# Block-diagonal products on TensorE: four 64x64 quadrants and two-bank PSUM instructions in place of 128x128 products

### Which function is being tuned?

```python
# x: (1, 16, 1024, 1024) float32 as (channel m, row t, column s); two layers in sequence, each:
wI = w + eye(16)
ret = einsum('BGMTS,GMN->BGNTS', x, wI)
hq = einsum('BGMTS,BTGIM->BGITS', x, qw1)              # rank I = 2, factors per row t
ret = ret + einsum('BGITS,BTGIM->BGMTS', hq, qw2)
hk = einsum('BGMTS,BSGIM->BGITS', x, kw1)              # the same per column s
ret = ret + einsum('BGITS,BSGIM->BGMTS', hk, kw2)
ret = ret + x * qdd.transpose(0, 2, 3, 1)[:, :, :, :, None]    # diagonal per row
ret = ret + x * kdd.transpose(0, 2, 3, 1)[:, :, :, None, :]    # diagonal per column
```

### What does the change do?

TensorE works on four 64x64 quadrants. Quadrant (i, j) multiplies partition half i with column half j and writes partition half j of bank i of a pair of banks. PSUM becomes three pairs for the fills and one pair in which TensorE makes blocks. The products write PSUM with strides, so that one instruction of ScalarE or VectorE takes 1,024 elements of both banks, with contiguous runs. The core's rows go in two parts of 64, and fills of different steps are interleaved (`FILL_ORDER`). Column weights of both layers stay in SBUF for both parts. Row blocks are made compact, once per layer, and copied out to all groups by a product with a selection matrix; column blocks come from products of masked factors, and VectorE adds the diagonal. Each batch of weights now takes 4 spreads, shared between ScalarE and VectorE.

```diff
-QUADRANT = 32
+HALF = 64
...
-NEAR = BANK // ROWS
-BANKS_EACH = ROWS // NEAR
+NEAR = BANK // HALF
+FILLS = PART_ROWS // NEAR
+FILL_PAIRS = 3
+MAKE_BANK = 2 * FILL_PAIRS
+SECOND_BANK = MAKE_BANK - 2
+QUADRANTS = ((0, 0), (1, 1), (0, 1), (1, 0))
...
+FILL_ORDER = (
+    [("rows0", 0, n) for n in range(FILLS)]
+    + [("columns0", 0, 0), ("columns0", 0, 1)]
+    + [f for n in range(2, FILLS) for f in (("columns0", 0, n), ("columns1", 0, n - 2))]
+    + [f for n in range(2) for f in (("columns1", 0, FILLS - 2 + n), ("rows1", 0, n))]
+    + [f for n in range(2, FILLS) for f in (("rows1", 0, n), ("rows0", 1, n - 2))]
+    + [f for n in range(2) for f in (("rows0", 1, FILLS - 2 + n), ("columns0", 1, n))]
+    + [f for n in range(2, FILLS) for f in (("columns0", 1, n), ("columns1", 1, n - 2))]
+    + [f for n in range(2) for f in (("columns1", 1, FILLS - 2 + n), ("rows1", 1, n))]
+    + [("rows1", 1, n) for n in range(2, FILLS)])
...
-        PS = [ctx.enter_context(nc.psum_tensor(f"PS{b}", [P, BANK], f32)) for b in range(BANKS)]
+        PS = ctx.enter_context(nc.psum_tensor("PS", [P, BANKS, BANK], f32))
...
+        def banks_of(fill):
+            return 2 * (FILL_ORDER.index(fill) % FILL_PAIRS)
...
+        def row_operands(batch, banks, group):
+            first = copy_banks(batch)
+            src = PS[:, first + banks.start:first + banks.stop, 0:ROW_BATCH // 2 * CH].rearrange(
+                "q h (t n) -> q h t n", n=CH)
+            dst = WR[:, ROW_WEIGHTS.index(batch) % ROW_SLOTS, :, CH * group:CH * (group + 1)].rearrange(
+                "q (h t) n -> q h t n", h=2)
+            return dst[:, banks], src
...
+        def rows_of(first):
+            return PS[:, first:first + 2].rearrange("q i (a s c) -> q i a (s c)", a=CHUNK2, c=PAIR)
+        def columns_of(first):
+            return PS[:, first:first + 2].rearrange("q i (a s c) -> q i a (s c)", s=NEAR, c=PAIR)
...
+                def load_row_right(layer):
+                    for h in range(2):
+                        sp.dma_start(RR[HALF * h:HALF * (h + 1), layer].rearrange("q i t n -> q (i t n)"),
+                                     row_right[layer, h].unsqueeze(0).broadcast_to(
+                                         [CH, ROW_BATCHES, RANK * CH * CH])).then_inc(row_right_loaded[layer], DMA)
...
+                    nc.gpsimd.tensor_tensor(SL[:, nth % 2].rearrange("q k (g n) -> q k g n", n=CH),
+                                            F[:, layer, 0, piece].unsqueeze(2).broadcast_to(shape),
+                                            mask[:, :].unsqueeze(1).unsqueeze(3).broadcast_to(shape), ALU.mult
+                                            ).then_inc(factors_laid, 1)
+                    shape = [P, 2 * NEAR8, NEAR, CH]
+                    nc.gpsimd.tensor_tensor(SR[:, nth % 2].rearrange("q k (v n) -> q k v n", n=CH),
+                                            F[:, layer, 1, piece].unsqueeze(2).broadcast_to(shape),
+                                            near8[:, :].unsqueeze(1).unsqueeze(3).broadcast_to(shape), ALU.mult
+                                            ).then_inc(factors_laid, 1)
...
+                def spread(step, nth):
+                    batch = (step, nth)
+                    wait_blocks(act, batch)
+                    for group in range(GROUPS_HALF - ACT_SPREADS[batch], GROUPS_HALF):
+                        dst, src = (column_operands(batch, group) if step in ("columns0", "columns1") else
+                                    row_operands(batch, slice(int(batch in SHARED_ROWS), 2), group))
+                        nc.scalar.activation(dst, src, ACT.Copy, scale=mask[:, group:group + 1]
+                                             ).then_inc(act_spread, 1)
...
+                    if step == "rows0":
+                        nc.scalar.activation(y_rows(n), rows_of(first), ACT.Copy).then_inc(act_done, 1)
+                    else:
+                        nc.scalar.activation(x_columns(part, n), columns_of(first), ACT.Copy).then_inc(act_done, 1)
...
+                def make_rows(layer):
+                    shape = [P, CH, CH]
+                    left = [RL[:, layer, i].unsqueeze(2).broadcast_to(shape) for i in range(FACTORS)]
+                    right = [RR[:, layer, i] for i in range(RANK)]
+                    wi = WI[:, layer].unsqueeze(1).broadcast_to(shape)
+                    diagonal = nc.vector.tensor_tensor(base[:, :, :], left[RANK],
+                                                       delta_rows[:, :].unsqueeze(1).broadcast_to(shape), ALU.mult)
+                    dve.wait_ge(row_right_loaded[layer], 2 * DMA)
+                    products = [nc.vector.tensor_tensor(right[i], left[i], right[i], ALU.mult) for i in range(RANK)]
+                    chained(diagonal, *products)
+                    chained(nc.vector.tensor_tensor(base[:, :, :], base[:, :, :], wi, ALU.add),
+                            nc.vector.tensor_tensor(right[0], right[0], right[1], ALU.add))
+                    nc.vector.tensor_tensor(right[0], right[0], base[:, :, :], ALU.add).then_inc(rows_made, 1)
...
+                    nc.vector.tensor_tensor(blocks, PS[:, MAKE_BANK:MAKE_BANK + 2], blocks, ALU.add
+                                            ).then_inc(summed, 1)
...
+                    if step == "columns0":
+                        dst, src = y_columns(n), columns_of(first)
+                    else:
+                        dst, src = x_rows(part, n), rows_of(first)
+                    nc.vector.tensor_tensor(dst, src, dst, ALU.add).then_inc(dve_done, 1)
...
+                for n in range(FILLS):
+                    add("columns0", 0, n)
+                    if n == 1:
+                        add_diagonal("columns0", 1)
+                        spread("columns0", 2)
+                    if n == 3:
+                        add_diagonal("columns1", 1)
+                        spread("columns1", 2)
+                    if n == 4:
+                        spread("columns0", 3)
+                    if n == 6:
+                        spread("rows1", 0)
+                        spread("columns1", 3)
...
-                    for v in range(NEAR):
-                        dst, src = PS[group % BANKS][:, ROWS * v:ROWS * (v + 1)], moving(NEAR * nth + v)
-                        if len(src.shape) == 3:
-                            dst = dst.rearrange("q (a c) -> q a c", c=PAIR)
-                        last = nc.tensor.matmul(dst, W[:, batch % WEIGHT_SLOTS, within + v].rearrange("q p n -> q (p n)"),
-                                                src, start=True, stop=True)
                     for v in range(NEAR):
+                        row = NEAR * n + v
+                        for i, j in QUADRANTS:
+                            source, at = (X[:, PART_PAIRS * part + row // PAIR, j, :, row % PAIR]
+                                          if step == "rows0" else Y[:, j, row // PAIR, :, row % PAIR]), HALF * i
+                            dst = PS[HALF * j:HALF * (j + 1), first + i].rearrange("q (a s c) -> q a s c", a=CHUNK2,
+                                                                                   c=PAIR)
+                            last = nc.tensor.matmul(dst[:, v // PAIR, :, v % PAIR],
+                                                    weights[at:at + HALF, row % ROW_BATCH], source[at:at + HALF],
+                                                    start=True, stop=True)
                     last.then_inc(full, 1)
...
+                    weights = W0 if step == "columns0" else W1
+                    first = banks_of(fill)
+                    for v in range(NEAR):
+                        col = NEAR * n + v
+                        for i, j in QUADRANTS:
+                            source = (X[:, PART_PAIRS * part:PART_PAIRS * (part + 1), j, col, :]
+                                      if step == "columns0" else Y[:, j, :, col, :])
+                            at = HALF * i
+                            dst = PS[HALF * j:HALF * (j + 1), first + i].rearrange("q (a s c) -> q a s c", s=NEAR,
+                                                                                   c=PAIR)
+                            last = nc.tensor.matmul(dst[:, :, v, :],
+                                                    weights[at:at + HALF, j, col], source[at:at + HALF],
+                                                    start=True, stop=True)
+                    last.then_inc(full, 1)
...
+                def fill_columns1(part, n):
+                    wait_dve_done(pe, ("columns0", part, n))
+                    fill_columns("columns1", part, n)
...
+                def copy_rows(step, nth):
...
+                    for h, i in QUADRANTS:
+                        last = nc.tensor.matmul(PS[HALF * i:HALF * (i + 1), first + h, 0:size],
+                                                pick[HALF * h:HALF * (h + 1), nth].rearrange("q g n -> q (g n)"),
```

(253 more changed lines are left out.)

378 lines of the change are left out of this document (175 added, 203 removed).

### What did one profiled run look like?

One profiled execution on the slowest core, in us unless ns is written; L12 is line 12 of the kernel. 1 busy time (PEld: TensorE's weight loads), 2 busy tenths in 40 slices (PEclk: granted clock), 3 DMA queues, 4 the chain that ended last, 5 costly groups with the idle time before them and its releaser, 6 DMA issues.

```text
span 156.0 us, 2682 instructions; the slowest of 8 cores (152.2 to 156.0 us)
## 1 busy us (share of the span) xinstructions
PE 130.8 (84%) x1054; PEld 129.4 (83%) x1054; DVE 130.8 (84%) x174; ACT 77.0 (49%) x126; POOL 84.6 (54%) x74
## 2 busy tenths in 40 slices
PE   6904996949931998945999999999999999999991
PEld 6904985939921997945999999999999999999991
DVE  2089999999999999999988778999998077777773
ACT  0049449742730358848029482667677795900000
POOL 8145994971998999999999999920000000000000
PEclk9995799995997599997799999999999999999999
DMA  2789999997555541402900000000000036777786
GB/s 60 135 308 307 312 321 335 345 251 233 202 168 206 210 170 51 129 2 88 315 0 4 0 0 0 4 0 0 0 4 0 0 137 273 296 299 294 305 328 230
DMA packets 8148, 24.66 MB, mean 158 GB/s; under 512 B 1072, under 2 KB 2096, under 8 KB 8136
## 3 DMA queue, kind: packets, MB, share of 16 engines
q1 hardware_dynamic: 8136, 24.50, 45.7%
HBM read 16.11 MB, written 8.39 MB: 157 GB/s over the span
## 4 chain that ended last, share of the span: by engine, by line
PE 52%; DVE 37%; DMA 4%; issue 4%; SPq 0%; DVEq 0%
PE PS L408 52%; DVE W L342 27%; DMA R<-in_row_right_dram 4%; DVE R L166 3%; DVE R L169 2%; DVE R L168 2%; DVE R L329 1%; DVE diag_dve L160 1%; SPq L197 0%; DVE X L374 0%; DVE Y L374 0%; DVE WI L363 0%; DVEq L140 0%
## 5 line engine op out<-in xcount | busy, mean ns | idle before, releaser
L408 PE MATMUL PS<-X,W 128*128 128x128 f32 x512 | 66.7, 294 | 20.5 <-issue 8.3
L408 PEld LDWEIGHTS PS<-X,W 128*128 128x128 f32 x512 | 65.5, 208 | 21.7 <-issue 16.4
L342 DVE TENSOR_SCALAR W<-R,mask 128x512 f32<-128x512 f32 (+1 forms) x75 | 59.3, 864 | 0.2
L408 PE MATMUL PS<-Y,W 128*128 128x128 f32 x512 | 57.8, 273 | 0.0
L408 PEld LDWEIGHTS PS<-Y,W 128*128 128x128 f32 x512 | 57.7, 188 | 0.0
L296 ACT ACTIVATE W<-R,mask 128x512 f32<-128x512 f32 (+1 forms) x61 | 36.2, 675 | 16.4 <-PE PS L408 11.4
L166 POOL TENSOR_TENSOR R<-L,R 128x512 f32<-128x512 f32 (+1 forms) x24 | 27.6, 1170 | 11.9 <-DMA R<-in_row_right_dram 5.0
L374 DVE TENSOR_TENSOR X<-PS,X 128x512 f32<-128x512 f32 x32 | 22.1, 692 | 11.3 <-PE PS L408 11.1
L290 ACT ACTIVATE Y<-PS 128x512 f32<-128x512 f32 x32 | 20.0, 637 | 21.3 <-PE PS L408 21.3
L290 ACT ACTIVATE X<-PS 128x512 f32<-128x512 f32 x32 | 19.7, 617 | 11.6 <-PE PS L408 11.6
L374 DVE TENSOR_TENSOR Y<-PS,Y 128x512 f32<-128x512 f32 x32 | 21.4, 699 | 3.5 <-PE PS L408 3.4
(11 more groups left out here) (13 smaller groups left out, 9.8 us busy)
## 6 DMA issues: line engine op xcount, KB each, us to landing
X<-in_x_dram SPq DMA_DIRECT2D x16, 512.0 KB, 16.8
out_dram<-X SPq DMA_DIRECT2D x13, 512.0 KB, 2.9
R<-in_col_right_dram SPq DMA_DIRECT2D x7, 512.0 KB
R<-in_row_right_dram SPq DMA_DIRECT2D x5, 512.0 KB
out_dram<-X SPq DMA_DIRECT2D x6, 256.0 KB, 2.4
R<-in_row_right_dram SPq DMA_DIRECT2D x2, 256.0 KB, 6.6
L<-in_col_left_dram SPq DMA_DIRECT2D x2, 192.0 KB, 15.1
L<-in_row_left_dram SPq DMA_DIRECT2D x1, 192.0 KB
```

What stands on the lines that cost most here:

```text
L342: nc.vector.tensor_scalar(W[:, batch % WEIGHT_SLOTS, first:first + count, p, :], R[:, batch % RIGHT_SLOTS, 0, first:first + count], mask[: ...
L408: last = nc.tensor.matmul(dst, W[:, batch % WEIGHT_SLOTS, within + v].rearrange("q p n -> q (p n)"), src, start=True, stop=True)
```

### What were the times without the change?

| | value |
|---|---|
| median of 3 runs | 155.87 us (155.68 to 156.65) |
| profiled execution, slowest core | 156.0 us (span; the cores 152.2 to 156.0 us) |
| TensorE busy, records | 130.8 us, x1054 |
| VectorE busy | 130.8 us |
| ScalarE busy | 77.0 us |
| GpSimd busy | 84.6 us |
| moved by DMA | 24.66 MB |

### What did the forecast say?

The prediction took TensorE's fills to bound the changed kernel, with VectorE and ScalarE below it. About 15 us before the first fill, 80 us of fills, 9 us of waits and 3 us at the end gave 107 us, likely 92 to 132.

### Faster or slower?

The kernel now needs 2.5% more time.

The changed kernel took 160.34 us (median of 5 runs, 159.59 to 160.90) against 156.65 us of the kernel before in the same runs (155.68 to 158.44): ratio 1.025, 95% interval [1.018, 1.032]. The ratios go by the fast runs alone, so they differ a little from the quotients of the medians. It is slower, by about 2.5%. The forecast was 107 us.

What follows compares the result with a forecast made beforehand.

Steps and rivals of the forecast that it cites:

- TensorE alone bounds the second half before, at 110 ns per pair: Kernel before, from 71 us on: TensorE alone sets the time, 81 us for 704 records, about 110 ns each.
- Four times as many records, half as long; about 20 ns each, 1.25 us for a fill, 80 us for 64 fills: TensorE's fills: 4,096 records of half the length, about 20 ns each, 1.25 us per 64-record fill, 80 us in all.
- A product keeps a quarter of its zeros: Weight blocks: 64x64 elements instead of 128x128 remove three quarters of the block-diagonal zeros.
- the prediction's 56 us for full overlap: TensorE's fills: 4,096 records at 55 ns need 225 us one by one, 56 us with all four quadrants overlapped.
- VectorE some 73 us, ScalarE some 62 us, both below TensorE: Load beside the fills: VectorE holds some 73 us, ScalarE 62 us, both below TensorE, though neither ends every wait.
- The 128 old spreads of 512 elements: Weight spreads: 128 instructions of 512 elements become 72, some of 256, 30 of them on VectorE, about 21 us.
- An addition of two banks: VectorE: adding two banks at once takes about 1.25 us, so 40 us for 32.
- About 15 us before the first fill: Opening: about 15 us for the first load, landed at 8 us before, then masks, blocks and spreads.
- 9 us of waits and 3 us at the end: 9 us where weights or loads come late and at engine turns; 3 us for the last addition and store.
- Slower only if the quadrants don't overlap, about 245 us; at half overlap 28 ns and 135 us: No overlap: 55 ns per record, TensorE 225 us, kernel about 245 us; half overlap: 28 ns, about 135 us. Slower: 0.05.
- the prediction's own 27 us outside the fills: Outside the fills: about 15 us before the first, 9 us of waits, 3 us for the last addition and store.

### Why was the prediction wrong?

**The main cause.** The change replaces each TensorE instruction by four short ones, and TensorE is then held by the arrival of its instructions. They come in blocks of 16,384 bytes, 128 record pairs, about every 3.9 us, while TensorE works through a block in 2.1 to 2.6 us. 33 blocks, 31 of their periods filling 120 of the 158 us, set the time. Three changes show it. With one bfloat16 pass for each product the kernel took 115.2 us with 17 blocks, and with the same pass issued twice, for the same result, 162.4 us with 33. With half the columns streamed by the same number of instructions it took 164.9 us instead of 160.3 us, and at full clock a block still came only 3.93 us behind the last (3.94 us with all columns), though TensorE was through with it 0.35 us sooner. With two tiles of 128 columns, half the instructions for as many columns, the pauses were gone (1% of the chain of waits instead of 24%), and it took 153.6 us.

Point by point:

- *TensorE alone bounds the second half before, at 110 ns per pair.* It held.
- *Four times as many records, half as long; about 20 ns each, 1.25 us for a fill, 80 us for 64 fills.* This is the step that failed, as the size of a term. The 20 ns were right inside bursts (128 pairs in 2.10 us for rows and 2.57 us for columns, 16 to 20 ns). But the sum took the pace inside a burst for that of the stage. With the pauses of 0.8 to 2.4 us behind each burst a pair costs 30.3 ns, and 4,096 pairs about 124 us. It was 44 us too low.
- *A product keeps a quarter of its zeros.* That was misread, without effect on the sum: a 128x128 weight has 14,336 zeros beside its eight blocks, two of 64x64 have 6,144, so four sevenths went. The work of the array is halved, as the prediction's 56 us for full overlap have it.
- *VectorE some 73 us, ScalarE some 62 us, both below TensorE.* They measured 71.3 and 57.3 us. (The 128 old spreads of 512 elements were 120, and 16 of 256.) An addition of two banks took 1.22 us (1.25 forecast) and an evacuation 1.03 us (1.1 forecast). The gain on these engines is real, but they were off the path by then: in the changed kernel they waited for TensorE.
- *About 15 us before the first fill.* It was 18.1 us, since making the row blocks on VectorE ended at 13.8 us and the table load and spreads of ScalarE came behind it.
- *9 us of waits and 3 us at the end.* Waits with a named cause were about that. The end was 4.3 us from the last product on. The 35 us of pauses without a named cause were in no term.
- *Slower only if the quadrants don't overlap, about 245 us; at half overlap 28 ns and 135 us.* The quadrants did overlap: 16 ns a pair is far below the 55 ns that the prediction gave a quadrant alone. The time ended on the slower side by another way, at a cost per record close to that of the half overlap. The sums of these two cases were too low as well: with the prediction's own 27 us outside the fills, 225 us make 252 and not 245, and 4,096 pairs at 28 ns, 115 us, make 142 and not 135.

The other terms add up about as forecast: the run with half of the fills' instructions (a bfloat16 pass) and the same work on all other engines took 115.2 us, within the range of 92 to 132, and there VectorE and TensorE shared the chain at 29% each. It is no float32 kernel, and its profiled core had a granted clock of 0.79, so it doesn't show what the changed kernel would take with instructions in time.

The profile before held the count, though not the price: its instruction queue row, 8 packets and 0.13 MB for 1,054 pairs, says that 4,308 pairs need 33. It also shows that each packet moved in 0.9 to 1.4 us. But with 14 us of work in each block nothing in it shows the pause that comes when a block is worked through in 2 us.

### What carries over to other kernels?

Splitting TensorE's work into smaller concurrent tiles multiplies its instructions. So count record pairs ahead of the change, divide by 128 for the blocks, and compare the work in a block with about 3.3 to 4.4 us, the period measured here; this kernel, with bursts of 2.1 to 2.6 us, was bound by instructions, whatever its busy shares say. A profile of that state is easy to know: equal bursts of the same number of records, "issue" pauses between them, no engine over two thirds busy. What helped here was fewer instructions: half as many passes took 115.2 us (in bfloat16's accuracy), and two tiles with 128 columns each, which stream the same columns but don't give the reference's output, 153.6 us.

### What did the runs show of the hardware?

- The block of instructions itself moves in 0.9 to 1.4 us on the profiled core, but one period at full clock was 3.3 us at the shortest, on any core of the changed kernel, and 3.66 us on average with nothing else moving. The next block starts to move only when the one before it is being worked on, never two ahead: in the quiet stretch of the profiled core each starts about 1.0 to 1.2 us behind the start of a burst, and 1.7 to 2.1 us behind it in its last three, while stores run at 250 to 290 GB/s. The next burst begins 1.3 to 1.5 us behind the landing.
- Four 64x64 quadrants with 64 columns in float32 work at 16 ns (rows) to 20 ns (columns) a pair, and a bfloat16 pass takes as long per record (2.11 and 2.53 us for a burst). With 32 columns instead of 64, at full clock, a burst of column products fell only from 2.56 to 2.21 us, so the columns streamed are the smaller part of this pace. Two tiles of 128 columns take 55 ns a pair in a quiet stretch of column products (162 pairs in 8.88 us) and 58 ns in the last row products (192 in 11.12 us).
- With half the columns, and so shorter bursts (2.21 us instead of 2.56 us of each 3.9 us), the profiled core's TensorE fell to 1.2 GHz (granted 0.50) and stayed there through the second half. Its bursts then took 3.64 us, and the kernel ended only 4.5 us behind the changed one, as the pauses took up much of the difference.
